# Six node columns a tile, key one-hots on ScalarE, and slot products in four column groups, in a graph network kernel

## What was changed

WIN goes from 7 to 6, so that a tile has six columns (96 elements wide instead of 112 after `widen`, 84 slots a chunk instead of 98), and W from 18 to 16. ScalarE makes the key one-hots in two passes each, relu(1 - |key - row|), instead of one VectorE comparison each. The four weight products and four bias products of `slot_sums` are put into four groups of 32 columns of the array, each with its own 32 partitions of the PSUM bank; the following turn multiplies by a stacked identity (`fold`) instead of an identity, which adds the four groups. The candidates now lie with the feature innermost, and the second key's product has 12 candidates instead of 13 (192 columns instead of 208).

```diff
-W = 18
+W = 16
-WIN = 7
+WIN = 6
...
+            def make_key_hot(g, c, s, r, n):
+
+                w = (CH - POOL_T[s]) * P
+                act.wait_ge(key_row_in[r], (n + g * SLOT_USES[r]) * 16)
+                if g > 0 or later(c, 1):
+                    act.wait_ge(key_hot_ready, c + g * CHUNKS)
+                for a in range(KEYS):
+                    nc.scalar.activation(key_far[:, a * EC:a * EC + w], key_row[r][:, 0:w], ACT.Abs, bias=keys[:, a:a + 1],
+                                         scale=-1.0).then_inc(key_far_made, 1)
+                if later(c, 2):
+                    act.wait_ge(pick_done, pairs_until(g, c) - PAIRS)
+                for a in range(KEYS):
+                    act.wait_ge(key_far_made, c * KEYS + (g * CHUNKS * KEYS + a + 1))
+                    last = nc.scalar.activation(key_hot[s][:, a * EC:a * EC + w], key_far[:, a * EC:a * EC + w], ACT.Relu,
+                                                bias=ones[:, 0:1], scale=-1.0)
+                last.then_inc(key_hot_ready, 1)
...
                         def step(c, s, r, n):
                             copy_window(g, c, s)
+                            if within(c, 2):
+                                make_key_hot(g, c + 2, s, (r + 2) % 4, n + (r + 2) // 4)
                             if later(c, 2):
                                 copy_slots(g, c - 2, s)
                             copy_sums(g, c, s)
...
-            def make_key_hot(g, c, s, r, n):
-                dve.wait_ge(key_row_in[r], (n + g * SLOT_USES[r]) * 16)
...
-                    last = nc.vector.tensor_scalar(key_hot[s][:, a * EC:a * EC + w], key_row[r][:, 0:w], keys[:, a:a + 1], None, ALU.is_equal)
...
-                        picked[:, j:j + m, :, :], pick_bank[j // 2][:, 0:m * LOWS * FEAT].rearrange("p (j f b) -> p j f b", j=m, f=FEAT),
-                        low.rearrange("p j (o b) -> p j o b", o=1).to_broadcast([P, m, FEAT, LOWS]), ALU.mult
+                        picked[:, j:j + m, :, :], pick_bank[j // 2][:, 0:m * LOWS * FEAT].rearrange("p (j b f) -> p j b f", j=m, f=FEAT),
+                        low.rearrange("p j (b o) -> p j b o", o=1).to_broadcast([P, m, LOWS, FEAT]), ALU.mult
...
-                nc.vector.tensor_reduce(xsrc[r][:, POOL_T[s]:CH, :], picked[:, 0:mine, :, :], AX.X, ALU.add).then_inc(xsrc_ready, 1)
+                nc.vector.tensor_reduce(xsrc[r][:, POOL_T[s]:CH, :], picked[:, 0:mine, :, :].rearrange("p j b f -> p j f b"), AX.X, ALU.add).then_inc(xsrc_ready, 1)
...
-                    for a in range(KEYS):
+                    for a, (t0, t1) in enumerate(((0, LOWS), (LOWS, NT))):
...
                 for r in range(4):
-                    mm(to, w2q[:, r, :], part[:, r, :], start=(r == 0), stop=False, skip_group_check=True)
-                by_tile = to.rearrange("p (j n) -> p j n", n=WIN)
+                    mm(slot_bank[r * 32:(r + 1) * 32, 0:SLOTS], w2q[:, r, :], part[:, r, :], start=True, stop=False,
+                       tile_position=(0, 32 * r), skip_group_check=True)
                 for q in range(4):
                     mine = len(range(q, CH, 4))
-                    last = mm(by_tile[:, q:CH:4, :], b2_rows[:, q, :], sums_sb[s][:, TW:TW + mine * WIN].rearrange("p (j n) -> p j n", n=WIN),
-                              start=False, stop=True, skip_group_check=True)
+                    to = slot_bank[q * 32:(q + 1) * 32, 0:SLOTS].rearrange("p (j n) -> p j n", n=WIN)[:, q:CH:4, :]
+                    last = mm(to, b2_rows[:, q, :], sums_sb[s][:, TW:TW + mine * WIN].rearrange("p (j n) -> p j n", n=WIN),
+                              start=False, stop=True, tile_position=(0, 32 * q), skip_group_check=True)
...
-                mm(place_bank[0:SLOTS, 0:FEAT], msg_sb[s], ident[0:FEAT, 0:FEAT], start=True, stop=True).then_inc(slot_turned, 1)
+                mm(place_bank[0:SLOTS, 0:FEAT], msg_sb[s], fold[:, :], start=True, stop=True).then_inc(slot_turned, 1)
```

More of the change, by code:

```diff
@@ L50, in gnn_kernel @@
 def gnn_kernel(nc, x_in, xg_in, src_in, src_flat, dst_in, first_in, edge_t, w1_in, b1_in, gw1_in, gb1_in, gw2_in, gb2_in,
-               w2_in, b2_in, b2_four, wih_t, whh_in, bih_in, bhh_in, ident_in, iota_in, wide_in, twice_h, twice_l, slot_in, keys_in, out):
+               w2_in, b2_in, w2_four, b2_four, fold_in, wih_t, whh_in, bih_in, bhh_in, ident_in, iota_in, wide_in, twice_h, twice_l, slot_in, keys_in, out):
     f32, i32, bf16, f16 = mybir.dt.float32, mybir.dt.int32, mybir.dt.bfloat16, mybir.dt.float16
@@ L78, in gnn_kernel @@
         key_row = [carve(EC // 2).bitcast(f16) for s in range(4)]
+        key_far = carve(KEYS * EC // 2).bitcast(f16)
         key_hot = [carve(KEYS * EC // 2).bitcast(bf16) for s in range(2)]
-        picked = carve(PE_MAX * FEAT * LOWS).rearrange("p (j f b) -> p j f b", f=FEAT, b=LOWS)
+        picked = carve(PE_MAX * FEAT * LOWS).rearrange("p (j b f) -> p j b f", f=FEAT, b=LOWS)
         xsrc_rows = [carve((CH + 1) * FEAT) for s in range(4)]
@@ L86, in gnn_kernel @@
         sums_sb = [carve(TW + XC) for s in range(2)]
-        msg_sb = [carve(SLOTS, FEAT) for s in range(2)]
+        msg_sb = [carve(SLOTS) for s in range(2)]
         slots_sb = [carve(FEAT, SLOTS) for s in range(2)]
@@ L121, in gnn_kernel @@
         at += 2 * NT * FEAT
[L122 to L128, removed]
+        table = rings[:, at:at + NT * FEAT].rearrange("p (t f) -> p t f", f=FEAT)
+        at += NT * FEAT
+        parts_all = rings[:, at:at + 3 * NT * FEAT // 2].bitcast(bf16)
+        assert max(at + 3 * NT * FEAT // 2, 2 * (HOT_H + HOT_L)) <= 5 * ALL + GROUP * FEAT + SLOTS
+        parts = parts_all.rearrange("p (k t f) -> p k t f", k=3, f=FEAT)
+        gcn_parts = parts_all.rearrange("p (t k f) -> p t k f", k=3, f=FEAT)
         carry = [sb(f"carry{s}", [P, PER, LS], bf16) for s in range(2)]
@@ L148, in gnn_kernel @@
         bhh = sb("bhh", [P, GATES])
-        w2q = sb("w2q", [128, 4, FEAT])
-        b2_rows = sb("b2_rows", [P, 4, FEAT])
+        w2q = sb("w2q", [P, 4, HIDDEN])
+        b2_rows = sb("b2_rows", [P, 4, HIDDEN])
+        fold = sb("fold", [P, FEAT])
         iota = sb("iota", [P, SPAN])
@@ L226, in gnn_kernel @@
         key_row_in = [sem(f"key_row_in{s}") for s in range(4)]
+        key_far_made = sem("key_far_made")
         key_hot_ready = sem("key_hot_ready")
@@ L269, in gnn_kernel @@
         out_stored = sem("out_stored")
-        N_CONSTS = 21
+        N_CONSTS = 19
         SORTED = "the general path is taken unless the nodes of every sub-chunk lie in order and within its columns"
@@ L318, in _ @@
                      (slot_matrix, slot_in), (turned[:, :], xg_in), (gw1_blocks, gw1_in), (keys[:, :], keys_in),
-                     (gw2_blocks[:, :], gw2_in), (b2_rows[:, :, :], b2_four),
+                     (gw2_blocks[:, :], gw2_in), (b2_rows[:, :, :], b2_four), (w2q[:, :, :], w2_four), (fold[:, :], fold_in),
                      (wih[:, :], wih_t),
                      (block_iota, wide_in), (b2row, b2_in), (w2row, w2_in)]
-            loads += [(w2q[q * HIDDEN:(q + 1) * HIDDEN, :, :],
-                       w2_in[:, q * 64:(q + 1) * 64].rearrange("k (i o) -> k i o", o=FEAT)) for q in range(4)]
             loads += [(gb[0][:, :], gb1_in.to_broadcast([P, FEAT])), (gb[1][:, :], gb2_in.to_broadcast([P, FEAT])),
@@ L480, in copy_msg @@
                     act.wait_ge(slot_turned, c + (g * CHUNKS - 1))
-                nc.scalar.activation(msg_sb[s], slot_bank[0:FEAT, 0:SLOTS], ACT.Copy).then_inc(msg_copied, 1)
+                nc.scalar.activation(msg_sb[s], slot_bank[:, 0:SLOTS], ACT.Copy).then_inc(msg_copied, 1)
             def copy_slots(g, c, s):
@@ L502, in _ @@
                     elif ph >= GRU1:
+                        if g == 0:
+                            make_key_hot(0, 0, 0, 0, 1)
+                            make_key_hot(0, 1, 1, 1, 1)
                         def step(c, s, r, n):
                             copy_window(g, c, s)
+                            if within(c, 2):
+                                make_key_hot(g, c + 2, s, (r + 2) % 4, n + (r + 2) // 4)
                             if later(c, 2):
@@ L513, in _ @@
                         copy_slots(g, CHUNKS - 1, 1)
+                        if g == 0:
+                            make_key_hot(1, 0, 0, 0, 1)
+                            make_key_hot(1, 1, 1, 1, 1)
                 with act.Else():
@@ L673, in take_idx @@
                 nc.vector.tensor_copy(idx[r][:, 0:POOL_T[r % 2]], gidx[:, ds(c * CH, POOL_T[r % 2])]).then_inc(idx_ready, 1)
-            def make_key_hot(g, c, s, r, n):
-                dve.wait_ge(key_row_in[r], (n + g * SLOT_USES[r]) * 16)
-                if later(c, 2):
-                    dve.wait_ge(pick_done, pairs_until(g, c) - PAIRS)
-                w = (CH - POOL_T[s]) * P
-                for a in range(KEYS):
-                    last = nc.vector.tensor_scalar(key_hot[s][:, a * EC:a * EC + w], key_row[r][:, 0:w], keys[:, a:a + 1], None, ALU.is_equal)
```

(42 more changed lines are left out.)

## What the kernel has to compute

```python
x = _layernorm(x + _L0_gnn_ref(x, edge_index, ...))       # two gcn_conv
w = jax.nn.relu(edgefeats @ fnet_w1 + fnet_b1) @ fnet_w2 + fnet_b2
W = w.reshape(-1, nc, nc)                                  # one 16x16 matrix an edge
for _ in range(NREPEATS):                                  # 2
    xj = hx[edge_src]
    m = jnp.einsum('ei,eio->eo', xj, W)
    agg = jax.ops.segment_sum(m, edge_dst, num_segments=n_nodes) * inv_deg[:, None]
    hx = _gru_cell(agg, hx, gru_w_ih, gru_w_hh, gru_b_ih, gru_b_hh)
```

## Where the time went without the edit

| what | value |
|---|---|
| profiled execution | 1402.22 us, span 1400.4 us |
| first stage, window 50 to 300 us | busy: PE 190.78, DVE 207.58, ACT 149.65 us |
| first message round, window 500 to 700 us | busy: PE 195.97, DVE 175.53, ACT 28.48, POOL 157.00 us |
| picking products in that window (L1014, 128x208 bf16) | 103.9 us busy, 1118 instructions |
| product with the table row's candidates in it (L709) | 49.6 us busy, 586 ns each |
| reduction over 13 candidates (L714) | 45.3 us busy, 1886 ns each |

### Its profile

One profiled execution on the slowest core, in us unless ns is written; L12 is line 12 of the kernel. 1 busy time (PEld: TensorE's weight loads), 2 busy tenths in 40 slices (PEclk: granted clock), 3 DMA queues, 4 the chain that ended last, 5 costly groups with the idle time before them and its releaser, 6 DMA issues.

```text
span 1400.4 us, 66551 instructions
## 1 busy us (share of the span) xinstructions
PE 1234.6 (88%) x26926; PEld 1045.9 (75%) x26927; DVE 1136.6 (81%) x1959; ACT 308.0 (22%) x762; POOL 771.9 (55%) x700
## 2 busy tenths in 40 slices
PE   2877787675899999999999996999999999999994
PEld 1555555564788888888888875888888888888884
DVE  8888899636888888888888874888888888888873
ACT  0766667400111111111111111011111111111111
POOL 0000000002777777777777761777777777777760
PEclk9999999887999999999999995999999999999995
DMA  2222222202232222222222211232222222222200
GB/s 59 79 85 81 79 85 81 85 17 73 59 69 64 62 62 62 62 62 64 69 67 62 62 37 50 51 65 64 62 62 68 68 64 62 62 62 64 73 16 7
DMA packets 75982, 87.10 MB, mean 62 GB/s; under 512 B 18600, under 2 KB 60417, under 8 KB 75905
## 3 DMA queue, kind: packets, MB, share of 16 engines
q1 hardware_dynamic: 53632, 80.22, 19.3%
q0 software_dynamic: 22272, 5.75, 5.4%
HBM read 71.30 MB, written 14.60 MB: 61 GB/s over the span
## 4 chain that ended last, share of the span: by engine, by line
PE 45%; POOL 23%; issue 14%; ACT 7%; DVE 7%; ACTq 2%; DMA 1%; DVEq 1%; POOLq 0%; SPq 0%
POOL arena L429 23%; PE psum L1014 19%; ACT arena L457 7%; PE psum L1046 7%; PE psum L1030 6%; PE psum L1002 3%; PE psum L1035 2%; PE psum L1154 2%; DVE rings L640 1%; ACTq L450 1%; PE psum L1059 1%; PE psum L990 1%; PE psum L1050 1%; PE psum L941 1%; PE psum L984 1%
## 5 line engine op out<-in xcount | busy, mean ns | idle before, releaser
L429 POOL DMA_INDIRECT arena<-table_dram,arena x696 | 771.7, 1109 | 587.1 <-DVE arena L673 340.8
L1014 PE MATMUL psum<-rings,arena 128*128 128x208 bf16 x5568 | 522.0, 254 | 6.2 <-DVE arena L681 5.8
L1014 PEld LDWEIGHTS psum<-rings,arena 128*128 128x128 bf16 x5568 | 493.1, 98 | 19.7 <-issue 6.5
L709 DVE TENSOR_TENSOR arena<-psum,arena 128x416 f32<-128x416 f32 x464 | 251.6, 585 | 34.4 <-PE psum L1014 27.6
L736 DVE TENSOR_TENSOR arena<-arena 128x1568 f32<-128x1568 f32 x116 | 207.9, 1792 | 19.1 <-issue 8.9
L714 DVE TENSOR_REDUCE arena<-arena 128x128 f32<-128x1664 f32 x116 | 218.8, 1886 | 4.0
L1046 PE MATMUL psum<-arena,w2q 128*16 128x98 f32 x928 | 180.8, 350 | 1.7 <-issue 1.7
L1030 PE MATMUL psum<-arena 128*32 128x28 f32 x12992 | 169.0, 197 | 14.3 <-DVE arena L736 8.6
L457 ACT ACTIVATE arena<-psum 128x468 f32 x272 | 159.2, 585 | 69.0 <-ACT arena L457 41.9
L1030 PEld LDWEIGHTS psum<-arena 128*32 128x32 f32 x12992 | 142.6, 109 | 32.3 <-issue 21.5
L1046 PEld LDWEIGHTS psum<-arena,w2q 128*16 128x16 f32 x928 | 94.3, 109 | 45.0 <-issue 1.8
(11 more groups left out here) (155 smaller groups left out, 850.4 us busy)
## 6 DMA issues: line engine op xcount, KB each, us to landing
arena<-keys_dram SPq DMA_DIRECT2D x116, 256.0 KB, 3.4
arena<-hidden_dram SPq DMA_DIRECT2D x116, 224.0 KB, 2.6
hidden_dram<-fresh SPq DMA_DIRECT2D x68, 192.0 KB, 1.9
arena<-table_dram,arena POOLq DMA_INDIRECT x696
edges_sb<-in_edge_t SPq DMA_DIRECT2D x68, 78.0 KB
table_dram<-rings SPq DMA_DIRECT2D x4, 200.0 KB, 1.9
fresh<-in_dst SPq DMA_DIRECT2D x1, 408.0 KB
gidx<-in_src SPq DMA_DIRECT2D x1, 408.0 KB
```

The source lines that it names most:

```text
L429: pool.indirect_dma_start(out=xsrc[r][:, j, :], out_offset=None, in_=rows[ph], in_offset=bass.IndirectOffsetOnAxis(ap=idx[r][:, j:j + 1], ...
L709: nc.vector.tensor_tensor(picked[:, j:j + m, :, :], pick_bank[j // 2][:, 0:m * LOWS * FEAT].rearrange("p (j f b) -> p j f b", j=m, f=FEAT) ...
L1014: last = mm(to, key_hot[s][:, a * EC + j * P:a * EC + (j + 1) * P], parts[:, k, a, :, :], start=(a == 0 and k == 0), stop=(a == KEYS - 1 a ...
```

## Expected

GpSimd's gathers were to bound the message rounds at 7.6 us a chunk: 116 chunks times 0.85 us saves 99 us, the first stage some 13 us, giving 1290 us, range 1265 to 1345.

## Timing with the edit

Faster: a run takes 2.9% less time than it did.

The kernel takes 1359.48 us after the change (median of 4 runs, 1358.12 to 1360.94), against 1400.54 us before it in the same comparison. The ratio is 0.9708, with a 95% interval of 0.968 to 0.9736. That is 41 us less, where 111 us were forecast, and it lies above the range of 1265 to 1345 us.

What follows compares the result with a forecast made beforehand.

Steps and rivals of the forecast that it cites:

- Who set the pace before: Message rounds: three engines nearly full, but key comparisons holding up GpSimd's gathers were what made it so slow, 8.45 us a chunk.
- GpSimd as the longest of the engines after the change: Message rounds: GpSimd's 7.5 us, say 7.6, a chunk exceeds TensorE's 7.0 and VectorE's 6.3; 116 chunks save 99 us.
- What held GpSimd up: Message rounds: VectorE's two key comparisons, 2 x 0.48 us, hold the gathers up by 0.95 us a chunk.
- The reduction over the candidates: Message rounds, VectorE: 7.4 us busy loses 0.9 for comparisons and 0.25 in widen, about 6.3; no reduction term.
- The engines' own savings: Message rounds, a chunk: weight passes 1.56 to some 0.5 us, TensorE about 7.0, ScalarE passes 1.0 to 1.2, filled to 5.3-6.
- The first stage: Before the rounds: the large one-hot of 1247 ns shrinks 0.18 us, products and copies too; 68 steps give some 13 us.
- The ways to the other side: Whole kernel: two ways to come out slower, the general path or ScalarE's passes; chance of slower 0.05.
- the general path of one tile at a time: Message rounds: six columns too few for some tile; 812 tiles a round, well over 5 us each, above 10000 us.
- ScalarE's passes holding its copies back: Message rounds: milder way to slower, in which a chunk takes 8.7 us and the kernel 1420 us.

## Review

### Why the prediction was right in its direction and wrong in its size

**The main cause of the measured outcome.** The kernel was forecast to lose 111 us and lost 41, because the hold-up of GpSimd's gathers stayed: it comes from `widen`, VectorE's product that spreads the source rows over the window, which reads two SBUF operands, and not from the key comparisons that the change moved away. A round has 348 gathers of 1.25 us from start to start, 434 us, plus the hold-up: 114.0 us in both rounds together before and 94.8 us after. With the old order of the candidates and with `widen` reading one operand from PSUM, the hold-up was 0.1 us and the kernel took 1265.67 us; the same kernel with both operands in SBUF took 1354.33 us. The 41 us that were gained came with the narrower window (six columns instead of seven), which made `widen` 1.56 us long instead of 1.79 and the first stage 18.5 us shorter. With the window's two constants alone the kernel took 1357.57 us, against 1359.48 us for the whole change; with everything but them it took 1404.49 us, no different from before. Between that last kernel and the whole change, both with room on TensorE, the hold-up fell from 122.4 to 94.8 us.

**Who set the pace before: the gathers and TensorE, both.** The prediction took it that the hold-up had made the kernel before slow. GpSimd indeed never paused there beyond its 0.30 us, and in the first round the chain of waits runs through the gathers (63.6% of 360 to 840 us, and 26.1% issue). In the second round it runs through TensorE, and `widen` (L736) hardly waited in either. TensorE's work fell with the change (busy 167.18 of 200 us instead of 195.97), so what kept the time up after it was the gathers. The chain from 900 to 1280 us, and `widen` on the page before:

```profile
by line: PE psum L1014 52.1%; PE psum L1046 17.3%; PE psum L1030 16.3%; PE psum L1035 5.3%; PE psum L1059 3.2%; PE psum L1050 2.4%; issue 2.1%; PE psum L1066 1.4%
...
L736 DVE TENSOR_TENSOR arena<-arena 128x1568 f32<-128x1568 f32 x116 | 207.9, 1792 | 19.1 <-issue 8.9
```

**GpSimd as the longest of the engines after the change: right.** The prediction said that after the change six gathers at 1.25 us, not TensorE or VectorE, would set a chunk's time, 7.6 us with what is left of the hold-up. They did set it, but at 8.28 us, as the hold-up was not gone. After the change `widen` waited 21.2 us and TensorE's window sums 28.3 us in a stretch of 200 us, while GpSimd never paused beyond its 0.30 us of issue.

**What held GpSimd up: wrong, and this is the step that failed.** The prediction put the 0.95 us a chunk down to VectorE's two key comparisons, because 2 x 0.48 us has the same length, and counted 99 us in the rounds for their removal; from first to last gather the two rounds became 12.9 and 6.3 us shorter. The hold-up was 0.98 us a chunk before (114.0 us over 116 chunks), but only 0.09 us of it stood beside a comparison, and 0.88 us inside `widen`.

The comparisons left VectorE, and the long gather stayed, 2.08 us in the trace after where it had been 2.26 us. Every gather that starts in the middle of `widen` ends 0.82 us after it. The test is the run in which ScalarE copies the window factors to PSUM and `widen` reads them there: it lasted as long (1555 ns), the stretch of all gathers together was 0.1 us, a round took 434 us (7.5 us a chunk, as the prediction had reckoned for gathers without hold-up), and the kernel, which also had the candidates' layout put back, took 1265.67 us. With that layout put back but `widen` left as it was, the kernel took 1354.33 us.

The Trainium skill, in "SBUF — State Buffer", section "Who interferes with whom", says that a VectorE instruction with two SBUF inputs contends with a GpSimd instruction that reads SBUF, as its second input comes through the shared read interface. By that rule, which the traces bear out (2.08 us beside a `widen` with two SBUF inputs, 0.94 us beside one with one), the prediction should have looked at `widen` first. The trace before allowed it too. The gather of 2.26 us started at 606.51 us, inside `widen` (L736); beside the comparisons (L681) stood one of 1.10 us:

```profile
603.85 1.10 POOL L429 DMA_INDIRECT arena<-table_dram,arena  x1 [0.30 <-issue]
...
603.66 0.87 DVE L681 TENSOR_SCALAR arena<-arena,keys 128x1024 bf16<-128x1024 f16 x2
...
606.16 1.79 DVE L736 TENSOR_TENSOR arena<-arena 128x1568 f32<-128x1568 f32 x1 [0.25 <-issue]
```

**The reduction over the candidates: left out of the sum.** The new layout makes it read with a stride of 16 floats, and it took 3001 ns instead of 1886. VectorE was expected at 6.3 us of work a chunk and had 7.3 (177.73 us over 24.2 chunks). This cost next to nothing, since VectorE waited for the gathers anyway: with the old layout put back the kernel took 1354.33 us, 5 us less, which is within the spread of the runs. The Trainium skill, "SBUF — State Buffer", section "Door 1: The DMA port swizzle", says that SBUF is read in lines of 16 bytes, and that an access that crosses to a new line pays. At a step of 16 floats each read here crosses to a new line, and the trace's 3.00 against 1.89 us agrees.

**The engines' own savings: right in size, worth nothing here.** The slot products took 0.51 us a chunk in four column groups (12.3 us over 24.2 chunks), where some 0.5 was expected of 1.56. TensorE came to 6.9 us a chunk, 7.0 expected. ScalarE's passes took 1.14 us each, within 1.0 to 1.2, filled it to 5.1 us a chunk (5.3 to 6 expected), and held TensorE back for 5.7 us in the whole kernel. They gained nothing as long as `widen` held the gathers up: with everything but the narrower window the ratio was 1.0007 (0.9986 to 1.0027). The key comparisons' own 10.5 us of hold-up went, but the gathers were then held longer inside `widen`, 122 us in all against 102. The parts are not worthless in themselves. With `widen` reading its factors from PSUM, the kernel without them (narrower window alone) took 1353.59 us, with TensorE busy 195.72 of 200 us, and with them 1265.67 us. No run here parts ScalarE's one-hots from the four column groups, so the 88 us belong to the two together.

**The first stage: right in kind, low in size.** 13 us were expected of it, and the first gather came 18.5 us earlier; the large one-hot went from 1247 to 1091 ns.

**The ways to the other side: did not come.** The prediction named two: the general path of one tile at a time, if six columns were too few for a tile, and ScalarE's passes holding its copies back, to 8.7 us a chunk. A chunk took 8.28 us. The 10000 us named for the former need some 6 us a tile, for which no run has a figure. Six columns were enough for every tile: the adjacency steps and the 116 chunks are in the trace after as they were before.

### What to carry to other kernels

When two engines are equally full, relieving one of them shows nothing until the other is relieved too. Here taking work off TensorE and VectorE was worth 88 us once `widen` no longer held the gathers up, and nothing before; and freeing the gathers alone, with TensorE as full as ever, gave 4 us (1357.57 to 1353.59 us). When instructions of one engine are now and then longer than their kind, line up their starts and ends with each instruction of the engine it may share an interface with, over many of them: lengths that happen to agree (2 x 0.48 and 0.95 us) prove nothing, while ends that always lie 0.82 us behind one instruction's end do. A VectorE product that runs beside gathers which set the pace, as `widen` did here, may be worth giving one operand in PSUM, if a bank has room at that time.

### What the runs showed of the hardware that was not expected

- A gather on GpSimd that started inside `widen`, with two SBUF inputs, was held: after the change it ended 0.81 to 0.83 us after the end of `widen`, whatever its start (114 of 115; the other started 0.03 us in and took 0.94 us). One that had started before went on at 0.94 us, and `widen` was no longer for it (1558 ns with and without). With one of the two inputs in PSUM the same operation took the same time (1555 against 1560 ns) and held nothing up.
- The products with one PSUM and one SBUF input (L726 after the change, 581 ns each) and the reduction (L731, 3001 ns) did not stretch gathers: of the 581 gathers after the change that start outside `widen`, two took over 1.0 us. The key comparisons stretched some gathers, by 0.16 us on average before the change (59 of 170 that overlapped one), and by 0.20 us with the window alone narrowed and its factors in PSUM.
- The stretch did not fall with the comparisons: with them and seven columns it was 114.0 us, without them and seven columns 122.4 us; with six columns 90.3 and 94.8 us.
- Summing 13 values that lie 16 floats apart took 1.80 ns a value read (3001 ns for 1664), against 1.13 ns for neighbouring ones (1886 ns).
- The same four weight products put into four column groups took 0.51 us a chunk (12.3 us for 24 chunks) with 84 columns; in one group they took 1.37 us with 84 columns (32.8 us, the window alone narrowed) and 1.56 with 98.
